# Inverse norms of queries and keys: from a GpSimd power to a ScalarE logarithm and exponential with a Newton step on VectorE, with new engine orders

### What is the reference?

```python
def l2norm(t):
    return t / jnp.maximum(jnp.linalg.norm(t, axis=-1, keepdims=True), 1e-12)
...
def attn_layer(x, Wqkv, qs, ksc, Wo):
    q, k, v = jnp.split(x @ Wqkv, 3, -1)          # 16 heads of 64
    q = l2norm(q) * qs
    k = l2norm(k) * ksc
    q = q * cos * scale + rotate_half(q) * sin * scale
    k = k * cos * inv + rotate_half(k) * sin * inv
    out = local_attention(q, k, v)                # windows of 64, own window and the one before
    return out @ Wo

def ffn_layer(x, g, bln, W1, b1, W2, b2):
    xn = layernorm(x) * g + bln
    a, gate = jnp.split(xn @ W1 + b1, 2, -1)
    return a * jax.nn.gelu(gate, approximate=False) @ W2 + b2

for i in range(DEPTH):                            # 6
    x = attn_layer(shift_tokens(x), ...) + x
    x = ffn_layer(shift_tokens(x), ...) + x
```

### Which lines change?

The clamp moves from GpSimd to VectorE ("clamp norms"). ScalarE takes the logarithm of the clamped sums and then the exponential of -1/2 times it ("root norms"). VectorE refines that root by one Newton step in three small operations ("refine norms"), for queries and keys together. The two powers on GpSimd are gone. ScalarE asks by name for a table set that holds both the logarithm and the exponential, once at the start and again after each gelu. All four lists are new orders: among other things GpSimd's `("rotate", 5, ...)` moves from lag 1 to lag 0 at the end of its list (lag 0 is one step earlier), and ScalarE, which had its tasks spread, has most of them in one slot.

```diff
--- before.py
+++ after.py
@@ -28,6 +28,7 @@
 BLOCKS = 2 * TILES
 HALF = P // 2
 SHIFT = 112
+ROOT_SET = "natural_log_exp_and_others"
...
 PE_SLOTS = [
-    [("qk", 4, 1)],
-    [("up", 0, 3), ("tr", 2, 1), ("weigh values", 0, 5), ("scores", 0, 2), ("tr", 3, 1), ("turn probs", 0, 4),
-     ("qk", 5, 1), ("up", 1, 3), ("tr", 4, 1), ("scores", 0, 1), ("weigh values", 0, 4)],
+    [("weigh values", 0, 7)],
+    [("scores", 0, 5)],
+    [("xnt", 0, 3)],
+    [("qk", 1, 1), ("turn probs", 0, 9), ("wo", 0, 2), ("qk", 2, 1), ("weigh values", 0, 9), ("scores", 0, 6),
+     ("tr", 0, 1), ("qk", 3, 1), ("turn probs", 0, 8), ("gate", 0, 3), ("gate", 1, 3), ("turn probs", 0, 7),
+     ("scores", 0, 5), ("weigh values", 0, 8), ("gate", 2, 3), ("tr", 1, 1), ("qk", 4, 1), ("scores", 0, 4),
+     ("weigh values", 0, 7), ("turn probs", 0, 6), ("tr", 2, 1), ("up", 0, 3), ("wo", 1, 2), ("tr", 3, 1),
+     ("qk", 5, 1), ("up", 1, 3), ("up", 2, 3), ("turn probs", 0, 5), ("scores", 0, 3), ("weigh values", 0, 6),
+     ("tr", 4, 1), ("qk", 6, 1), ("w2", 0, 3), ("qk", 7, 1), ("turn probs", 0, 4), ("weigh values", 0, 5),
+     ("scores", 0, 2), ("w2_last", 0, 3), ("wo", 2, 2), ("scores", 0, 1), ("weigh values", 0, 4), ("v", 0, 1),
+     ("v", 1, 1), ("turn probs", 0, 3), ("wo", 3, 2), ("v", 2, 1), ("xt", 0, 0), ("v", 3, 1), ("turn probs", 0, 2),
+     ("tr", 5, 1), ("weigh values", 0, 3), ("scores", 0, 0)],
+    [("tr", 6, 1)],
     [],
-    [("turn probs", 0, 5), ("qk", 6, 1), ("up", 2, 3), ("qk", 7, 1)],
-    [("weigh values", 0, 6), ("scores", 0, 3), ("turn probs", 0, 5), ("v", 0, 1), ("w2", 0, 3),
-     ("weigh values", 0, 5), ("scores", 0, 2), ("turn probs", 0, 4), ("wo", 2, 2), ("w2_last", 0, 3), ("v", 1, 1),
-     ("wo", 3, 2), ("tr", 5, 1), ("v", 2, 1), ("v", 3, 1), ("xt", 0, 0), ("turn probs", 0, 3),
-     ("weigh values", 0, 4), ("scores", 0, 1), ("tr", 6, 1), ("tr", 7, 1), ("qk", 0, 0), ("weigh values", 0, 3),
-     ("scores", 0, 0)],
-    [("xnt", 0, 2)],
-    [("qk", 1, 0), ("turn probs", 0, 4), ("wo", 0, 1), ("qk", 2, 0), ("weigh values", 0, 4), ("scores", 0, 1),
-     ("tr", 0, 0), ("turn probs", 0, 3), ("qk", 3, 0), ("weigh values", 0, 3), ("gate", 0, 2), ("gate", 1, 2),
-     ("turn probs", 0, 2), ("gate", 2, 2), ("tr", 1, 0), ("scores", 0, 0)],
-    [("wo", 1, 1)],
+    [("tr", 7, 1)],
+    [("qk", 0, 0)],
 ]
 DVE_SLOTS = [
     [],
-    [("invert", 0, 5), ("low rows", 0, 3), ("qk", 2, 1), ("mask", 0, 4), ("qk", 3, 1), ("gate", 0, 3),
-     ("gate", 1, 3), ("low outputs", 0, 6), ("gate", 2, 3), ("mask", 0, 3), ("invert", 0, 4), ("wo", 1, 2),
-     ("norm keys", 0, 1), ("qk", 4, 1), ("up", 0, 3), ("mask", 0, 2), ("invert", 0, 3), ("low outputs", 0, 5),
-     ("scale queries", 0, 1), ("qk", 5, 1), ("up", 1, 3), ("invert", 0, 2), ("low outputs", 0, 4), ("mask", 0, 1),
-     ("qk", 6, 1), ("up", 2, 3), ("low hidden", 0, 3), ("low hidden", 1, 3), ("mask", 0, 0), ("low outputs", 0, 3),
-     ("invert", 0, 1)],
-    [("qk", 7, 1)],
-    [("invert", 0, 2)],
-    [("low hidden", 2, 3), ("low outputs", 0, 5)],
-    [("mask", 0, 3), ("wo", 2, 2), ("add ffn", 0, 3), ("invert", 0, 3), ("wo", 3, 2), ("norm keys", 1, 1),
-     ("scale queries", 1, 1), ("row stats", 0, 2), ("xt", 0, 0), ("mask", 0, 2), ("low outputs", 0, 5),
-     ("norm rows", 0, 2), ("qk", 0, 0), ("low outputs", 0, 4), ("xnt", 0, 2), ("mask", 0, 1), ("invert", 0, 2),
-     ("wo", 0, 1), ("qk", 1, 0)],
-    [],
-    [("low outputs", 0, 5)],
+    [("scale queries", 0, 1), ("qk", 5, 1)],
+    [("up", 2, 3)],
+    [("invert", 0, 4), ("low hidden", 0, 3), ("low hidden", 1, 3)],
+    [("low outputs", 0, 7), ("mask", 0, 4), ("qk", 6, 1), ("low hidden", 2, 3), ("low outputs", 0, 6),
+     ("mask", 0, 3), ("invert", 0, 4), ("add ffn", 0, 3), ("qk", 7, 1), ("wo", 2, 2), ("clamp norms", 1, 1),
+     ("low outputs", 0, 5), ("refine norms", 1, 1), ("invert", 0, 3), ("mask", 0, 2), ("wo", 3, 2)],
+    [("scale queries", 1, 1)],
+    [("norm keys", 1, 1), ("invert", 0, 4), ("xt", 0, 0), ("row stats", 0, 2), ("mask", 0, 3), ("low outputs", 0, 6),
+     ("norm rows", 0, 2), ("qk", 0, 0), ("invert", 0, 3), ("low outputs", 0, 5), ("xnt", 0, 2), ("mask", 0, 2),
+     ("qk", 1, 0), ("wo", 0, 1), ("low rows", 0, 2), ("qk", 2, 0), ("mask", 0, 1), ("invert", 0, 2),
+     ("low outputs", 0, 4), ("qk", 3, 0), ("gate", 0, 2), ("gate", 1, 2), ("clamp norms", 0, 0), ("mask", 0, 0),
+     ("invert", 0, 1), ("low outputs", 0, 3), ("gate", 2, 2), ("refine norms", 0, 0), ("invert", 0, 0),
+     ("norm keys", 0, 0)],
+    [("qk", 4, 0), ("up", 0, 2), ("wo", 1, 1), ("mask", 0, 0), ("low outputs", 0, 3), ("up", 1, 2)],
 ]
 ACT_SLOTS = [
-    [("move turned", 0, 6), ("exponentials", 0, 4), ("high outputs", 0, 6), ("xnt", 0, 3), ("qk", 2, 1),
-     ("tr", 0, 1), ("move turned", 0, 5), ("high outputs", 0, 5), ("qk", 3, 1), ("exponentials", 0, 3),
-     ("move turned", 0, 4), ("tr", 1, 1), ("gelu", 0, 3), ("qk", 4, 1), ("exponentials", 0, 2)],
-    [("tr", 2, 1), ("tr", 3, 1), ("high outputs", 0, 5), ("qk", 5, 1), ("move turned", 0, 4), ("exponentials", 0, 2),
-     ("tr", 4, 1), ("high outputs", 0, 4), ("move turned", 0, 3), ("up", 0, 3), ("qk", 6, 1), ("exponentials", 0, 1),
-     ("qk", 7, 1), ("high outputs", 0, 3), ("up", 1, 3), ("move turned", 0, 2), ("exponentials", 0, 0), ("up", 2, 3),
-     ("move turned", 0, 1), ("high outputs", 0, 2), ("v", 0, 1)],
-    [("exponentials", 0, 0), ("v", 1, 1), ("tr", 5, 1), ("v", 2, 1), ("xt", 0, 0)],
-    [("v", 3, 1), ("high outputs", 0, 3)],
-    [("move turned", 0, 3), ("tr", 6, 1)],
-    [("tr", 7, 1), ("qk", 0, 0), ("high outputs", 0, 4)],
-    [("exponentials", 0, 3)],
-    [("qk", 1, 0)],
+    [],
+    [("tr", 7, 2), ("qk", 0, 1), ("exponentials", 0, 6), ("high outputs", 0, 8), ("qk", 1, 1), ("xnt", 0, 3),
+     ("move turned", 0, 7), ("high outputs", 0, 7), ("qk", 2, 1), ("tr", 0, 1), ("exponentials", 0, 5), ("qk", 3, 1),
+     ("move turned", 0, 6), ("exponentials", 0, 4), ("move turned", 0, 5), ("root norms", 0, 1),
+     ("high outputs", 0, 6), ("exponentials", 0, 3), ("tr", 1, 1), ("qk", 4, 1), ("gelu", 0, 3), ("tr", 2, 1),
+     ("high outputs", 0, 5), ("tr", 3, 1), ("move turned", 0, 4), ("up", 0, 3), ("qk", 5, 1), ("exponentials", 0, 2),
+     ("up", 1, 3), ("move turned", 0, 3), ("qk", 6, 1), ("high outputs", 0, 4), ("tr", 4, 1), ("up", 2, 3),
+     ("exponentials", 0, 1), ("high outputs", 0, 3), ("qk", 7, 1), ("move turned", 0, 2), ("high outputs", 0, 2),
+     ("exponentials", 0, 0)],
+    [],
+    [],
+    [],
+    [("root norms", 1, 1), ("v", 0, 1), ("v", 1, 1), ("move turned", 0, 5), ("exponentials", 0, 3), ("v", 2, 1),
+     ("xt", 0, 0), ("v", 3, 1)],
+    [("tr", 5, 1), ("move turned", 0, 5), ("tr", 6, 1), ("high outputs", 0, 6)],
+    [],
 ]
 POOL_SLOTS = [
-    [((17, 18), 3, 0), ("rotate", 5, 1)],
     [],
-    [("normalise", 0, 3), ((3, 4), 1, 0), ((4, 5), 1, 0), ((10, 11), 2, 0), ((11, 12), 2, 0), ((18, 19), 3, 0),
-     ((19, 20), 3, 0), ("rotate", 6, 1), ("normalise", 0, 2), ("rotate", 7, 1), ("normalise", 0, 1),
-     ("inverse norms", 1, 1), ("rope tables", 0, 0), ((20, 21), 3, 0), ("normalise", 0, 0), ((12, 13), 2, 0),
-     ("inverse deviation", 0, 2), ((5, 6), 1, 0), ((0, 1), 0, 0), ((21, 22), 3, 0), ((13, 14), 2, 0),
-     ("rotate", 0, 0), ((6, 7), 1, 0), ((14, 15), 2, 0)],
-    [("normalise", 0, 0)],
-    [("rotate", 1, 0)],
+    [((2, 3), 1, 0)],
+    [((3, 4), 1, 0), ("rotate", 6, 1), ((18, 19), 3, 0), ("normalise", 0, 2)],
+    [((4, 5), 1, 0)],
+    [("normalise", 0, 3), ("rotate", 7, 1), ((19, 20), 3, 0), ("rope tables", 0, 0), ("normalise", 0, 2),
+     ((12, 13), 2, 0), ("inverse deviation", 0, 2), ((13, 14), 2, 0), ((5, 6), 1, 0), ((0, 1), 0, 0),
+     ("rotate", 0, 0), ("normalise", 0, 1), ((20, 21), 3, 0)],
+    [("rotate", 1, 0), ((21, 22), 3, 0), ((1, 2), 0, 0)],
     [],
-    [((7, 8), 1, 0), ((22, 23), 3, 0), ((15, 16), 2, 0), ((1, 2), 0, 0), ("rotate", 2, 0), ("normalise", 0, 2),
-     ("rotate", 3, 0), ("inverse norms", 0, 0), ("normalise", 0, 1), ((8, 9), 1, 0), ("rotate", 4, 0),
-     ((16, 17), 2, 0), ((23, 24), 3, 0)],
-    [((2, 3), 0, 0), ("normalise", 0, 1), ((9, 10), 1, 0), ((24, 25), 3, 0)],
+    [((6, 7), 1, 0), ("rotate", 2, 0), ("normalise", 0, 3), ((14, 15), 2, 0), ("rotate", 3, 0), ("normalise", 0, 2),
+     ((7, 8), 1, 0), ((8, 9), 1, 0), ("normalise", 0, 1), ((15, 16), 2, 0), ("rotate", 4, 0), ((16, 17), 2, 0),
+     ((22, 23), 3, 0), ((23, 24), 3, 0), ((9, 10), 1, 0), ("rotate", 5, 0), ((17, 18), 2, 0), ("normalise", 0, 0),
+     ((24, 25), 3, 0), ((10, 11), 1, 0), ((11, 12), 1, 0)],
 ]
 
 
@@ -144,6 +147,8 @@
     ss = sb("ss", [P, 2, 16])
     ssc = sb("ssc", [P, 2, 16])
     rn = sb("rn", [P, 2, 16])
+    root = sb("root", [P, 2, 16])
+    step_ = sb("step_", [P, 2, 16])
     minus_half = sb("minus_half", [P, 32])
     qsc = sb("qsc", [P, PAIRS, 4])
     qkT = sb("qkT", [P, 2, PAIRS, SEQ])
@@ -197,7 +202,7 @@
     gelu_done, hh_ready = sem("gelu_done"), sem("hh_ready")
 
```

(65 more changed lines are left out.)

### What did one profiled run look like?

The page is one execution under the profiler, slowest core; times in us unless marked ns, Lnnn a source line. Parts: engine busy times, 40 slices in busy tenths (PEclk is TensorE's granted clock), DMA queues, the critical chain, the costliest instruction groups (busy, mean ns, idle before and its releaser), DMA issues. The chain is left out here.

```text
span 3429.6 us, 94606 instructions
## 1 busy us (share of the span) xinstructions
PE 3222.5 (94%) x30208; PEld 2758.7 (80%) x30208; DVE 2793.9 (81%) x8934; ACT 2520.9 (74%) x6928; POOL 2257.1 (66%) x2027
## 2 busy tenths in 40 slices
PE   6996699999999999999999999999999999869978
PEld 5774588888888888888888888888888888757768
DVE  6995488888888888888888888888888888569944
ACT  6884577777778777777778777787777778559942
POOL 6764655589765797667975579855788665256520
PEclk9998899999999999999999999999999999979999
DMA  2100000011000110000100001100010000020000
GB/s 69 50 31 26 17 9 9 4 35 39 21 9 4 32 41 22 5 8 26 41 28 5 8 22 41 30 6 8 22 41 28 8 5 4 3 72 20 11 5 22
DMA packets 37289, 76.00 MB, mean 22 GB/s; under 512 B 6096, under 2 KB 14496, under 8 KB 36896
## 3 DMA queue, kind: packets, MB, share of 16 engines
q0 software_dynamic: 12144, 40.66, 4.4%
q1 hardware_dynamic: 25008, 33.72, 2.9%
HBM read 54.46 MB, written 4.19 MB: 17 GB/s over the span
## 5 line engine op out<-in xcount | busy, mean ns | idle before, releaser
L668 ACT ACTIVATE probs<-probs,nbias,qsc 128x128 f32<-128x128 f32 x1536 | 740.6, 485 | 122.6 <-DVE nbias L461 121.8
L834 POOL TENSOR_TENSOR qk_tok<-qk_tok,rot_tmp 128x512 f32<-128x512 f32 x384 | 495.7, 1291 | 383.3 <-DVE rot_tmp L508 380.8
L827 POOL TENSOR_TENSOR probs<-probs,rinv 128x512 f32<-128x512 f32 x384 | 434.1, 1131 | 226.7 <-DVE rinv L445 226.7
L256 PE MATMUL ps_mm<-wh,xth 128*128 128x512 f32 x1152 | 484.7, 421 | 30.5 <-DVE rot_tmp L508 25.8
L258 PE MATMUL ps_mm<-wh,xtl 128*128 128x512 f32 x1152 | 456.5, 396 | 0.0
L257 PE MATMUL ps_mm<-wl,xth 128*128 128x512 f32 x1152 | 455.8, 396 | 0.0
L455 DVE CUSTOM_DVE_ANT_0 probs<-ps_sim,mask 128x128 f32<-128x128 f32 x1536 | 352.0, 284 | 62.5 <-PE ps_pt L393 38.6
L688 ACT ACTIVATE squares<-ps_mm 128x512 f32<-128x512 f32 x384 | 229.9, 599 | 151.6 <-PE ps_mm L258 120.8
L256 PE MATMUL ps_mm<-xnh,wh 128*114 128x256 f32 x1152 | 331.6, 288 | 5.6 <-DVE xnl L550 2.6
L258 PE MATMUL ps_mm<-xnh,wl 128*114 128x256 f32 x1152 | 324.5, 282 | 0.0
L257 PE MATMUL ps_mm<-xnl,wh 128*114 128x256 f32 x1152 | 323.9, 281 | 0.0
(11 more groups left out here) (262 smaller groups left out, 10174.7 us busy)
## 6 DMA issues: line engine op xcount, KB each, us to landing
raw<-in_stack_w POOLq DMA_DIRECT2D x98, 256.0 KB, 3.0
ycur<-y SPq DMA_DIRECT2D x48, 256.0 KB, 2.3
raw<-in_stack_w POOLq DMA_DIRECT2D x33, 228.0 KB, 2.9
a_raw<-in_stack_w POOLq DMA_DIRECT2D x16, 256.0 KB, 3.0
shifted<-y SPq DMA_DIRECT2D x48, 56.0 KB, 1.9
c_raw_int<-in_ffn_w POOLq DMA_DIRECT2D x9, 256.0 KB, 3.1
y<-in_x SPq DMA_DIRECT2D x8, 256.0 KB, 2.7
a_c_in_tile<-in_ctx SPq DMA_DIRECT2D x8, 256.0 KB, 2.9
```

The source lines that it names most:

```text
L256: pe.matmul(out, lhs_h, rhs_h, start=start, stop=False, **kw)
L668: mm = sc.activation(probs[:, r % 2, c, :], probs[:, r % 2, c, :], ACT.Exp, bias=nbias[:, r, c:c + 1], scale=qsc[:, p, c:c + 1], accum_out ...
L827: gp.tensor_tensor(probs[:, r % 2], probs[:, r % 2], rinv[:, r, :].unsqueeze(2).broadcast_to([P, BLOCKS, P]), ALU.mult).then_inc(normed, 1)
L834: gp.tensor_tensor(qk_tok[:, which, t, :], qk_tok[:, which, t, :], rot_tmp[:], ALU.add).then_inc(qk_rotated, 1)
```

### How fast was the old version?

| what | value |
|---|---|
| median of 3 runs | 3431.55 us (3429.42 to 3436.63) |
| the profiled execution | 3431.39 us, span 3429.6 us, mean granted clock 0.979 |
| busy over the span | PE 94%, PEld 80%, DVE 81%, ACT 74%, POOL 66% |
| the stack from 1000 to 2800 us, PE busy | 596.40, 593.66, 595.14 us of each 600 us |
| the same, DVE busy | 518.41, 521.29, 516.82 us of each 600 us |
| the same, ACT busy | 468.21, 464.76, 466.30 us of each 600 us |
| the same, POOL busy | 425.07, 468.72, 422.46 us of each 600 us |
| 1000 to 2800 us, ACT table loads | 33 before the gelu, 33 before the exponentials, 1283 ns each |
| 1000 to 2800 us, gelu (one for each step) | 33 of 1489 ns |
| 1000 to 2800 us, DVE ops of 128 x 4 and 128 x 16 | L461 158 ns, L566 169 ns, L569 174 ns |

### Did it help?

The kernel now needs 2.5% more time.

The changed kernel takes 3517.76 us, the median of 4 runs (3514.87 to 3520.36), beside 3430.49 us of the kernel before: 1.0249 times as long, with a 95% interval of 1.0234 to 1.0264. It is some 86 us slower. The forecast was 3421 us, with 3406 to 3443 as the range.

The account below looks back on a forecast made before the run. The matrix engine was taken to set the pace, so only its waits and the stack's edges could move. Half of a possible 21 us, less about 1 us or nothing in filling, gave some 10 us gained: 3421 us, range 3406 to 3443.

Parts of the forecast that it names:

- The gelu's two table loads stay two: On ScalarE in each step: the named set holds both root functions and the softmax's exponential, so no load is added.
- The matrix engine's own work is unchanged: In the stack, 1000 to 2800 us: the matrix engine waits only 14.6 us; the rest of each 54.5 us step stays.
- Half of the waits, 10 us, would go: Matrix engine's waits in the stack: losing all would gain 21 us over 48 steps; half, 10 us, was taken.
- VectorE gets 1.3 us of small operations: VectorE in each step: eight small operations of 158 to 174 ns, about 1.3 us on 47 us busy.
- ScalarE's and VectorE's parts of the root as the way to the other side: New order, busier VectorE and ScalarE's roots cost the matrix engine half a microsecond per step: 3455 us; slower: chance 0.20.
- Filling the stack: While the stack fills: GpSimd's late weight units start and end some 4 us later, about 1 us lost or nothing.

### Why was the prediction wrong?

- **The main cause.** The change asks for the table set of the logarithm and the exponential by name, directly behind the gelu. Of the two table loads in each step, the second so moved from ahead of the exponentials to ahead of a copy of turned queries and keys that needs no table, and that the matrix engine waits for. The kernel went from 3430.49 us to 3517.76, 86 us slower. The copy started at 1526.65 us, at the end of a load of 1.28 us, and the matrix engine went on at 1527.37. With that load put behind the copies and one VectorE inversion moved, the kernel took 3466.63 us and not 3517.76; with the inversion alone moved 3513.61. So 47 of the 86 us are the place of one load, as measured with the inversion moved in both runs; the load moved with the inversion in its old place was not run. Both the load and the order are in this: the new ScalarE list has the gelu directly ahead of that copy. With the gelu put behind that copy instead, the kernel took 3534.96 us, since VectorE needs the gelu.
- **"The gelu's two table loads stay two", and so were put at no cost.** The count is true: 32 and 32 of 1283 ns in 1800 us, as 33 and 33 before. By the Trainium skill, page "ScalarE: Activation LUTs", section "Table sets: the hidden batching unit", one set holds both functions, and the trace agrees, since no third load appears. The step that failed was to count the loads and not ask what stands behind them in the queue.
- **What a load costs.** 1.28 us, in this trace: the load starts at 1525.36, some 0.02 us after the gelu's end, and the copy at 1526.65. The Trainium skill, page "ScalarE: Activation LUTs", section "What ACT_TABLE_LOAD costs", gives the same 1283 ns and about 1380 ns of drain beside it; the trace shows no such time around either load, and the measurement decides.
- **The matrix engine's own work is unchanged, so only its waits, 14.6 us between 1000 and 2800 us, can move.** The work stayed, and that it bounds the step was right, but the conclusion failed twice. An engine that waits for nothing is one late signal from waiting: the other engines' orders were new as well. And the waits as listed understate a stall, 0.8 us of a step for 1.9 us more. By the starts of its matmuls, the eight turnings of probabilities took 4.22 us in a step for 3.21 before. With the load and the inversion moved they still took 4.18 us and the step was still 0.93 us longer than before the change: these eight are 0.97 us of it, the turnings of queries and keys took 0.39 us less, and all the other tasks together 0.35 us more. Part of it is ScalarE's second root ahead of the value copies, since in the changed kernel with the roots left out the longest of the eight turnings took 0.44 us for 0.69. Another part goes with the neighbours: a turning of probabilities followed by scores or by the weighing of values took 0.53 us on the mean in either kernel, and in the kernel before one followed by a split projection took 0.36 to 0.41. The kernel before has one of the slower kind in each step and the changed one three, which by these figures is some 0.3 us, an estimate. No run tried the neighbours alone, so that part is argued and not shown.
- **Half of the waits, 10 us, would go.** None did. The wait for the layer norm's rows stayed at 10.2 us (11.6 before), although GpSimd was freed of 559 us of powers. The powers were not what held those rows back. All of these waits stand in the steps in which GpSimd splits a weight unit beside VectorE's four scalings of the rows: one scaling took 1.43 us beside a split of 1.26 us, where it takes 0.34 alone, and the four 2.74 us for 1.11. The change leaves these splits on GpSimd. No run moved them, so the cause rests on their falling together, 12 steps of 12 before and 8 of 8 after.
- **VectorE gets 1.3 us of small operations.** It was 1.7 us: eight of 192 to 239 ns. They cover 32 columns, and the rows that they were sized by 4 and 16. That error cost nothing. Without the Newton step, six of the eight gone, the kernel took 3516.22 us.
- **ScalarE's and VectorE's parts of the root as the way to the other side.** Half a microsecond in each step was named, with a chance of 0.20 for any slowdown, and 1.84 was measured. For the tasks of the roots themselves the half microsecond was near: with none of them and all else as changed the kernel took 3490.93 us, 27 us less, and a step 0.50 us less. What was missed is the rest, the place of the load first of all. How much the roots cost depends on the place: in the orders of the kernel before they took it to 3579.28 us, and with one clamp and one root at other places to 3509.46.
- **Filling the stack.** While the stack fills, GpSimd's late weight units hold the matrix engine. They end at 368.1 us, and at 363.4 before the change: 4.7 us later, where some 4 us had been forecast. The first step's layer norm comes 0.7 us later, where 1 us or nothing had been forecast. This step held.

What stays open is the sharing of the last 35 us (3466.63 us against 3431) between the second root's place, the neighbours on the matrix engine and the rest.

### What carries over to other kernels?

A table load is a task in ScalarE's queue like any other: put it behind the copies that need no table and that somebody waits for, ahead of the first function that needs it. In the kernel before, which asks for no set by name, it stood directly ahead of that function. In a kernel whose matrix engine is 99% busy, work taken off an engine that nobody waits for gives nothing, and each hand-over between two in-order queues (clamp, root, refine) can stop both (3579.28 us with the roots in the old orders, 3509.46 with two of their tasks at other places): look at what stands behind each new task in its queue, and who waits for that. When one wait is taken away and the time stays, look for the wait that has grown by as much; two waits side by side may have to go together. Here the one taken away alone, with the inversion, gave nothing that can be told from noise (3513.61 us for 3517.76).

### What did the runs show that was not expected?

Some 35 us of lost time can hide in a busy time: PE's listed waits grew by 24.6 us in 1800 us while its steps grew by 1.9 us each, some 60 us over 32 steps, part of it because the modelled end of each matmul runs 0.16 us past the next one's start and covers a short stall. VectorE and GpSimd slow each other when both work on large tiles in SBUF: the pair of key scalings took 2.12 us beside a normalisation, which itself took 1.41, and 1.29 without; a normalisation alone takes 1.04. By the Trainium skill, page "SBUF — State Buffer", section "SBUF: two separate sides", the two engines share a pair of ports that one instruction holds for its whole length; the trace agrees nearly, as the scaling lost 0.83 us beside a normalisation of 1.04. The new roots and orders brought more of that: the low halves of the hidden rows took 1152 ns on the mean, 921 before, and one scaling of the keys 927 ns, 816 before.
